# Logits of the gate from split operands, placed behind the last messages of the slot

**Trace summary.** How to read it: one execution, slowest core, us unless ns; L and a number is a source line. 1 busy time by engine, 2 the same in 40 slices (tenths; PEclk the granted TensorE clock), 3 DMA queues, 4 the chain that set the end, 5 groups by cost and what they waited for, 6 DMA issues and landing times.

```text
span 1479.9 us, 29590 instructions
## 1 busy us (share of the span) xinstructions
PE 1393.8 (94%) x9042; PEld 1305.7 (88%) x9042; DVE 1170.3 (79%) x3185; ACT 1075.6 (73%) x2197; POOL 908.0 (61%) x942
## 2 busy tenths in 40 slices
PE   8943789999999999999999999999999999999998
PEld 6932678999999999999999999999999999999997
DVE  5655677888989888888888888888888888666664
ACT  3432667778877878777777777778787877777776
POOL 3625777777777777777777777777777776000000
PEclk7576799999999999999999999999999999999999
DMA  8566777767676777767676776777777776344444
GB/s 289 183 202 188 248 219 217 227 194 247 208 242 210 240 223 219 220 216 238 213 240 210 236 216 219 222 229 225 230 220 226 219 226 218 104 134 126 136 124 132
DMA packets 177539, 308.36 MB, mean 208 GB/s; under 512 B 40874, under 2 KB 79718, under 8 KB 177382
## 3 DMA queue, kind: packets, MB, share of 16 engines
q1 hardware_dynamic: 128742, 176.99, 37.0%
q0 software_dynamic: 42240, 122.61, 28.3%
q10 hardware_dynamic: 6400, 6.82, 1.3%
HBM read 285.68 MB, written 20.64 MB: 207 GB/s over the span
## 4 chain that ended last, share of the span: by engine, by line
PE 78%; POOL 6%; issue 3%; DVE 3%; ACT 1%; DMA 1%; DVEq 0%; ACTq 0%; POOLq 0%
PE bank L877 23%; PE bank L882 11%; PE bank L883 11%; PE bank L884 11%; PE bank L926 6%; POOL rows L127 6%; PE bank L927 6%; PE bank L928 6%; PE bank L867 1%; PE bank L946 1%; PE bank L939 1%; ACT h_f L1041 1%; DMA rows<-xn_table,step 1%; PE bank L963 0%; PE bank L953 0%
## 5 line engine op out<-in xcount | busy, mean ns | idle before, releaser
L127 POOL DMA_INDIRECT rows<-xn_table,step x880 | 869.6, 988 | 305.6 <-issue 257.4
L1041 ACT ACTIVATE h_f<-bank,bn_c,bn_s 128x384 f32<-128x384 f32 (+1 forms) x544 | 355.8, 654 | 189.0 <-PE bank L884 186.1
L877 PE MATMUL bank<-rows,hot 128*128 128x258 f32 x1760 | 427.6, 387 | 9.7 <-issue 9.7
L1024 ACT ACTIVATE rows<-rows 128x256 f32<-128x256 f32 x880 | 376.2, 497 | 77.6 <-DVE rows L1156 77.1
L877 PEld LDWEIGHTS bank<-rows,hot 128*128 128x128 f32 x1760 | 335.0, 193 | 50.0 <-issue 11.1
L1259 DVE TENSOR_TENSOR h_lo<-h_f,h_hi 128x384 fp32r<-128x384 f32 (+1 forms) x272 | 146.4, 543 | 157.4 <-ACT h_hi L1056 156.1
L926 PE MATMUL bank<-wh,h_hi 128*128 128x256 f32 x784 | 244.6, 312 | 10.2 <-issue 10.2
L927 PE MATMUL bank<-wh,h_lo 128*128 128x256 f32 x784 | 220.8, 282 | 0.0
L928 PE MATMUL bank<-wl,h_hi 128*128 128x256 f32 x784 | 219.5, 280 | 0.0
L1177 DVE TENSOR_TENSOR acc<-acc,bank 128x258 f32 x440 | 183.3, 417 | 12.1 <-PE bank L877 11.3
L1162 DVE TENSOR_TENSOR hot<-iota,step 128x256 f32<-128x256 f32 x440 | 184.4, 419 | 0.0
(11 more groups left out here) (176 smaller groups left out, 1935.9 us busy)
## 6 DMA issues: line engine op xcount, KB each, us to landing
wl<-wl_rows SPq DMA_DIRECT2D x408, 256.0 KB
hot_t<-dst_rows SPq DMA_DIRECT2D x110, 256.0 KB
rows<-xn_table,step POOLq DMA_INDIRECT x880
xt_f<-xn_table SPq DMA_DIRECT2D x15, 384.0 KB
xg<-in_x SPq DMA_DIRECT2D x15, 384.0 KB
out<-acc SPq DMA_DIRECT2D x15, 384.0 KB
xn_table<-rows ACTq DMA_DIRECT2D x4, 1088.0 KB, 6.8
rows<-in_x SPq DMA_DIRECT2D x4, 1024.0 KB, 8.4
```

Of the source, the lines that this page charges most:

```text
L127: pool.indirect_dma_start(out=rows[:, r, s, :], out_offset=None, in_=table_ap, in_offset=bass.IndirectOffsetOnAxis(ap=step[:, r, s:s + 1], ...
L877: mm = M(prod[s % 2][:, 0:MW], hot[:, s, h, :], rows[:, k % RING, s * H + h, 0:MW], start=(h == 0), stop=(h == H - 1))
L1024: A(rows[:, r, s, 0:D], rows[:, r, s, 0:D], ACT.Copy, scale=rows[:, r, s, D:D + 1]).then_inc(msg_ready, 1)
L1041: A(h_f[:, m, 0:T], zed[m][:, 0:T], ACT.Relu, bias=bn_c[:, layer, 2 * e + m:2 * e + m + 1], scale=bn_s[:, layer, 2 * e + m:2 * e + m + 1]) ...
```

**Old kernel.**

- median of 3 runs: 1484.3 us (1478.87 to 1485.89)
- the profiled execution: 1481.92 us, span 1479.9 us
- TensorE, matmuls: 1393.8 us busy, 94% of the span
- TensorE, weight loads: 1305.7 us, 88%
- VectorE: 1170.3 us, 79%
- ScalarE: 1075.6 us, 73%
- GpSimd: 908.0 us, 61%
- mean granted TensorE clock: 0.958
- logits, L946: 196 matmul instructions, 23.8 us, mean 254 ns

**Computes.**

```python
# x: (6250, 256), 100000 edges (src, dst), D = 256, experts E = 8
def gnn(Xe, src, dst, W_dis):
    q = Xe @ W_dis.T * 0.25
    E = sum(q[src] * q[dst], axis=-1)
    aij, rij = relu(E), relu(-E)
    A_sum, R_sum = segment_sum(aij, dst), segment_sum(rij, dst)
    XeA_sum = segment_sum(Xe[src] * aij[:, None], dst)
    return (XeA_sum + Xe * R_sum[:, None]) / (A_sum + R_sum + 0.01)[:, None]

def ffn(x, ...):                                  # x: (1, 6250, 256)
    w = softmax(mean(x, axis=0) @ Wr + br)        # the gate; Wr: (256, 8)
    h = relu(bn1(einsum('bfd,edh->bfeh', x, W1) + b1))
    h = relu(bn2(einsum('bfeh,ehk->bfek', h, W2) + b2))
    y = einsum('bfeh,ehd->bfed', h, Wo) + bo
    return einsum('bfed,fe->bfd', y, w)

x = x + gnn(layernorm(x), src, dst, W_dis)
x = x + ffn(layernorm(x)[None], ...)[0]
```

**Change tried.** The logits are computed from the high and low parts of the turned rows, `xh` and `xl`, that the experts' first layer uses, instead of from `xt_f`. `Wr` is split once, at the beginning, into a high and a low part that stand side by side in `wr_s` (16 columns for each half of D). Each block takes, for each half, one product of `xh` with all 16 columns and one of `xl` with the 8 high ones; VectorE adds the two halves of the result in `softmax_1`. TensorE waits for the split (`c_split`) instead of for the turned rows (`c_xtf`), and in slot 7 the call stands behind messages 2 and 3 and `q_of_destinations` instead of behind messages 0 and 1. For the first group, ahead of the slots, the call stays where it was.

```diff
--- before.py
+++ after.py
@@ -102,6 +102,7 @@
         bn_s = sb(top, "bn_s", [P, 2, 2 * NE], F32)
         bn_c = sb(top, "bn_c", [P, 2, 2 * NE], F32)
         wr_sb = sb(top, "wr_sb", [P, KC, NE], F32)
+        wr_s = sb(top, "wr_s", [P, KC, 2 * NE], F32R)
         br_sb = sb(top, "br_sb", [P, NE], F32)
         bo_s = sb(top, "bo_s", [64 + NE, D], F32R)
         acc = sb(top, "acc", [P, NB * MW], F32)
@@ -619,6 +620,8 @@
                 dve.wait_ge(q_copied, XB)
                 split_q(slice(0, XB * LC), rows[:].rearrange("p c b r -> p (c b) r")[:, :, D:ROW], 1)
                 dve.wait_ge(small_in, 48)
+                link(V.tensor_copy(wr_s[:, :, 0:NE], wr_sb[:]))
+                V.tensor_tensor(wr_s[:, :, NE:], wr_sb[:], wr_s[:, :, 0:NE].bitcast(F32), ALU.subtract)
                 link(V.memset(bo_s[:].bitcast(F32), 0.0))
                 link(V.tensor_copy(bo_s[0:NE], bo_sb[:]))
                 V.tensor_copy(bo_s[32:32 + NE], bo_s[0:NE].bitcast(F32))
@@ -940,11 +943,13 @@
                     mm.then_inc(c_xt, 1)
 
                 def logits(g):
-                    pe.wait_ge(c_xtf, 2 * (g + 1))
+                    pe.wait_ge(c_split, g + 1)
                     for j in range(SIZE[g]):
+                        at_j = j * 2 * NE
                         for k in range(KC):
-                            mm = M(misc[:, j * NE:(j + 1) * NE], xt_f[:, k, j * P:(j + 1) * P], wr_sb[:, k, :],
-                                   start=(k == 0), stop=(k == KC - 1))
+                            cols = slice(j * P, (j + 1) * P)
+                            M(misc[:, at_j:at_j + 2 * NE], xh[:, k, cols], wr_s[:, k, :], start=(k == 0), stop=False, skip_group_check=True)
+                            mm = M(misc[:, at_j:at_j + NE], xl[:, k, cols], wr_s[:, k, 0:NE], start=False, stop=(k == KC - 1), skip_group_check=True)
                     mm.then_inc(c_lg, 1)
 
                 def turn_gates(g):
@@ -986,8 +991,6 @@
                         messages(k, 1)
                     if g is not None and e == 6:
                         turn(g, 0)
-                    if g is not None and e == 7:
-                        logits(g)
                     if slot < NE * NG and e == 2:
                         biases(slot // NE, 0)
                     if k is None and two:
@@ -1004,6 +1007,8 @@
                         q_of_destinations(k + 2)
                     if g is not None and e == 6:
                         turn(g, 1)
+                    if g is not None and e == 7:
+                        logits(g)
                     if slot < NE * NG and e == 0:
                         turn_gates(slot // NE)
                     if slot < NE * NG and e == 2 and SIZE[slot // NE] > 2:
@@ -1225,8 +1230,9 @@
                     nb = SIZE[g]
                     dve.wait_ge(c_lg, g + 1)
                     l = lg[:, 0:nb, :]
-                    link(V.tensor_tensor(l, misc[:, 0:nb * NE].rearrange("p (b e) -> p b e", e=NE),
-                                         br_sb[:].unsqueeze(1).broadcast_to([P, nb, NE]), ALU.add))
+                    parts = misc[:, 0:nb * 2 * NE].rearrange("p (b t e) -> p b t e", t=2, e=NE)
+                    link(V.tensor_tensor(l, parts[:, :, 0, :], br_sb[:].unsqueeze(1).broadcast_to([P, nb, NE]), ALU.add))
+                    link(V.tensor_tensor(l, l, parts[:, :, 1, :], ALU.add))
                     link(V.tensor_reduce(lmax[:, 0:nb], l, AX.X, ALU.max))
                     V.tensor_tensor(l, l, lmax[:, 0:nb].unsqueeze(2).broadcast_to([P, nb, NE]), ALU.subtract).then_inc(c_sub, 1)
```

**Forecast.** The prediction took TensorE to set the pace where the change acts. Unchanged passes and a hidden move gave no gain, the first group lost 1.1 us once, the sum was +1 us: 1484.5 us, range 1475 to 1491.

**Outcome.** New time over old: 1.0032, so close to no change.

| | before | with the change |
|---|---|---|
| median of 22 runs each | 1481.43 us (1475.16 to 1485.89) | 1486.38 us (1482.0 to 1491.51) |
| ratio | 1 | 1.0032, 95% interval 1.002 to 1.0044 |
| the profiled execution, its span | 1479.9 us | 1484.7 us |

The change costs about 5 us, by the interval 3 to 6.5. That is inside half a per cent, and clear of zero.

What follows compares the result with a forecast made beforehand.

Steps and rivals of the forecast that it cites:

- the same number of passes at the same price: TensorE's logits: again twelve passes per group of three blocks, about 0.10 us each, some 1.25 us, no gain over 17 groups.
- My 0.103 us: TensorE's time per pass in the old logits: 1.24 us for twelve passes in a group of three blocks.
- the move sets no new wait: Logits behind the last messages: TensorE arrives near 747.8 us, low part of x written by 746.6, so no wait.
- the first group: Before the first group the logits stand behind the split, ending at 165.08 where they began at 163.95: 1.1 us lost once.
- Its margin of 1 us: In the group near 742 us the low part of x is written over 1 us before TensorE reaches the logits' new place.
- VectorE's one addition more: One small VectorE addition, about 0.2 us with its link, in a group of 84 us where VectorE isn't the limit.
- an fp32r load could follow its forerunner in half of 0.103 us: Faster rival at TensorE's logits: 196 passes save about 10 us, kernel 1474 us; chance 0.14 for faster by over 0.5%.
- the later logits would hold up the transfers behind them: Slower rival: next group's transfers wait for later logits, about 1 us per group, 1500 us; chance 0.08 for over 0.5% slower.

**Why the prediction was nearly right, and what it missed.**

The forecast was no difference that counts: 1484.5 us, range 1475 to 1491. The time is 1486.38 us against 1481.43 us before, ratio 1.0032 (1.002 to 1.0044). It lies within half a per cent, but the change is really slower, by about 5 us where I had 1. Some of the closeness is luck: the forecast started from 1484.3 us, the median of three runs before, which 22 runs put at 1481.43 us.

**The main cause of the result: the logits cost TensorE the same number of passes at the same price.** A float32 product was already recorded as two passes, so six products made twelve; the split takes four one-pass products for a block, again twelve, each with a full load of 128x128 weights. The loads last 191 to 192 ns, as before. In both kernels the passes start 0.112 us apart. My 0.103 us was 1.24 us divided by twelve; at the old place the second pass starts 0.028 us behind the first, and that alone makes the row shorter. With the old float32 products put at the new place the twelve took 1.34 us, and the split ones take 1.34 us there too. With half of the passes left out the kernel took 1477.3 us, 9 us less than with the change by the medians and 10.4 us by the ratios (7 to 14 us by their intervals): 0.106 us for a pass. "Products of one pass" only saves where the number of all passes falls, and here it did not.

The Trainium skill, in "TensorE: Matmul & The Clock Gate", section "LDWEIGHTS (loading the stationary operand)", lets a weight load take its columns divided by 1.2, in ns; 128 columns make 107 ns. This trace agrees within 5 ns: passes of 8 and 16 columns follow each other at 0.112 us. The Trainium skill says on the same page, "TensorE: Matmul & The Clock Gate", section "Weight-path perf modes — Fast Weight Load (FWL) and DoubleRow", that the fast weight load brings nothing for fp32. The trace fits that too: the bf16 loads last 96 ns, those of the fp32r parts and of float32 191 and 192 ns.

**Right: where the group is full, the move sets no new wait.** I had the split end more than 1 us before TensorE gets to the logits; with the change it ended at 749.55 us, and the logits began at 750.58. With the old products moved there the kernel took 1480.99 us (ratio 1.0008, 0.9993 to 1.0023). That the place is needed was shown by the opposite: with the new products at the old place it took 1588.98 us.

**Right at its place, but not shown to last: the first group.** I expected 1.1 us lost once, since the logits stand behind the split there. TensorE's idle time before the first weight load of the logits grew from 0.86 to 2.05 us, by 1.2 us. From the fourth to the fifth batch's sum of weights (`e_sc`) the traces show 4.86 us before and 6.25 us with the change (6.32 us where the addresses were kept, 4.87 us with the old products moved): 1.4 us. Two batches on it can't be seen any more: from the fourth to the seventh sum it is 25.4 us before and 23.4 us with the change, and in all traces 24.4 to 25.7 us with the old products and 22.3 to 24.7 us with the new ones. So no trace shows that this loss lives to the end. The head scatters by more than that from run to run.

**Missed: the last three groups.** The step that failed was to take one group, at 742 us, for all of them. Its margin of 1 us comes from the messages that stand between the split and the logits. Once the batches have run out, the slots have no messages and TensorE gets to the logits too early: it waits 0.66, 0.66 and 0.26 us for the low part of the rows. With the logits of those slots put one step later the stretch from the last batch to the end took 216.93 us for 218.28 us: 1.3 us. Before the change it took 217.24 us. The second group waits too, 0.5 us, though it has messages.

**Missed: where the other tensors stand.** `wr_s` is allocated ahead of nearly everything and moves it by 128 bytes in each partition. With that tensor alone added, and never read, four slots without work for the next group took 40.79 us for 40.70; all five kernels that have it in that place show 40.79 us, all three that haven't show 40.70, among them the whole change with `wr_s` allocated last. 0.022 us for 107 slots are an estimated 2.4 us. But this is a part, and no run shows it to be the main one: with the addresses kept the kernel was still slower by a ratio of 1.0036 (1.002 to 1.0051), and with the tensor alone it was 1.0009 (0.9994 to 1.0024).

**The sum.** The tail's 1.3 us, the second group's 0.5 us and up to 2.4 us for the addresses are at most 4.2 us, where 5.0 were measured (3 to 6.5). Over the 83 batches up to the last one, a stretch that holds neither the head nor the tail, the traces take 872.4 us before, 872.8 us with the place alone, 873.4 us with the whole change and the addresses kept, 874.3 us with the tail moved, 874.6 us with the change and 875.1 us with the tensor alone. That gives the addresses 1.2 to 2.7 us, and 1.0 us to the place, the products and VectorE's one addition more together. These are single traces. The ratios say the same more coarsely: the three kernels with the new products near their new place (the change, with the addresses kept, with the tail moved) are at 1.0028 to 1.0036, the two with the old products at 1.0008 and 1.0009. What stays open is how the 5 us divide: the intervals of these ratios overlap, the kernel with the addresses kept was not faster than the change, and the head, which scatters by up to 8 us between traces, may hold a part. No version has VectorE's additional addition alone.

**The two rivals.** That an fp32r load could follow its forerunner in half of 0.103 us, and save 10 us, is refuted by the 0.112 us between the new passes. That the later logits would hold up the transfers behind them is not seen: with the old products moved to the later place the kernel took 1480.99 us, and after 200 us GpSimd waited 2.7 us for the tables of steps in 9 waits, before and after alike.

**What to carry to other kernels.**

Count passes and weight loads, not products: with 8 or 16 columns to stream a pass costs its load of 128x128 weights, about 0.11 us, in float32 or in a split part, so a split that needs as many loads gains nothing. This holds for few columns: in the same trace the two passes of a float32 product with 258 columns start 0.217 us apart, those of fp32r operands with 256 columns 0.12 us. By an estimate from these, three passes in fp32r (0.36 us) take less there than the two in float32 (0.43 us). What could win here is fewer passes, which half of them left out showed (0.7% against the change, but without the low part of the rows), or the small operand as the one that is loaded (the loads of 8 columns of `gate` last 84 ns in the trace before, for 192), which was not tried. A margin between a wait and what it waits for has to be read in each kind of slot, the first and the last above all, since the work that covers it in the middle may be gone there.

**What the runs showed of the hardware that was not expected.**

- With the new products at the old place TensorE went on at the half clock after its waits. One case: idle for 4.2 us up to 882.3 us, the granted clock 1.00 before and during it, then 0.50 to 0.52 (the level of 1.2 GHz) until about 889 us, in which the 384-column passes stood 0.32 us apart instead of 0.176. The half clock came with each of the 16 waits of 3.1 to 5.2 us, but not at the same point: seven times the clock fell at least 1.6 us before the wait ended, twice (at 792 and 1158 us) only 1.3 and 1.1 us after it, and it stayed low for 3.4 to 10.2 us. The stall was paid for nearly twice: 116 us more in the profiled execution, for 64 us of waits.
- A tensor of 128 bytes in each partition that nothing reads made the 384-column passes slower, 0.1763 us for 0.1745, and the passes of 256 columns a little faster, 0.1185 us for 0.1191 (from `wh,h_lo` to `wl,h_hi`, 384 and 381 pairs). It came with the tensor in five builds out of five and was missing in three out of three without it; why is open.
- The same twelve passes took 1.26 us between float32 messages and layer 3, and 1.34 us between the bf16 products on `q_parts` and layer 3. The difference is one distance: behind the float32 messages the second pass starts 0.028 us after the first, all others 0.11 us apart. The slot as a whole was no longer for it: the kernel with only the place changed stayed at ratio 1.0008.
